# Narrow cross attention: engine order from a list schedule, and the leftover keys gathered by GpSimd before they are turned

**Profile.** One profiled execution on the slowest core, in us unless ns is written; L12 is line 12 of the kernel. 1 busy time (PEld: TensorE's weight loads), 2 busy tenths in 40 slices (PEclk: granted clock), 3 DMA queues, 4 the chain that ended last, 5 costly groups with the idle time before them and its releaser, 6 DMA issues. The chain is left out here.

```text
span 1582.5 us, 28326 instructions
## 1 busy us (share of the span) xinstructions
PE 1334.6 (84%) x10075; PEld 1045.3 (66%) x10075; DVE 1021.2 (65%) x2009; ACT 874.1 (55%) x2183; POOL 462.3 (29%) x610
## 2 busy tenths in 40 slices
PE   5899999996999999689996656888853899999975
PEld 3534444354899998568874435776652788988973
DVE  5787787545566655466679865666536677777743
ACT  5336666754656655352106645656530777777743
POOL 5312222173433334220006551000002244444420
PEclk9979999999999999799998677989976999999997
DMA  3835442000000000300003001111014566666724
GB/s 83 225 55 145 61 63 42 2 5 27 1 2 2 1 1 2 109 5 1 1 1 89 1 20 31 31 41 27 16 49 130 171 210 206 205 205 202 223 89 160
DMA packets 97968, 116.33 MB, mean 74 GB/s; under 512 B 23470, under 2 KB 83236, under 8 KB 97828
## 3 DMA queue, kind: packets, MB, share of 16 engines
q1 hardware_dynamic: 88403, 99.96, 23.9%
q0 software_dynamic: 4416, 12.06, 2.2%
q10 hardware_dynamic: 5008, 2.49, 0.6%
HBM read 88.61 MB, written 16.55 MB: 66 GB/s over the span
## 5 line engine op out<-in xcount | busy, mean ns | idle before, releaser
L827 ACT ACTIVATE sa_probs<-ps 128x512 f32<-128x512 f32 (+1 forms) x304 | 154.5, 578 | 87.0 <-PE ps L780 85.8
L851 DVE TENSOR_REDUCE sa_top<-ps 128x2 f32<-128x1024 f32 (+3 forms) x160 | 171.9, 1115 | 40.1 <-PE ps L756 25.8
L2489 PE MATMUL ps<-me_h,me_w_parts 128*128 128x256 f32 x1104 | 141.4, 288 | 18.5 <-issue 16.8
L2489 PEld LDWEIGHTS ps<-me_h,me_w_parts 128*128 128x128 f32 x1104 | 136.3, 192 | 23.4 <-issue 20.0
L3043 ACT ACTIVATE room<-ps,cx_top 128x154 f32<-128x154 f32 x256 | 97.0, 389 | 89.8 <-DVE cx_top L3107 89.8
L2503 PE MATMUL ps<-me_w_parts,me_mid 128*128 128x256 f32 x1104 | 136.5, 283 | 6.2 <-DVE me_result L2583 6.0
L2503 PEld LDWEIGHTS ps<-me_w_parts,me_mid 128*128 128x128 f32 x1104 | 132.6, 188 | 10.3 <-issue 10.3
L2553 ACT ACTIVATE me_full<-ps,me_b 128x256 f32<-128x256 f32 x184 | 94.6, 514 | 69.2 <-PE ps L2489 66.2
L2566 DVE TENSOR_TENSOR me_w_parts<-me_chunk,me_w_parts 128x1024 fp32r<-128x1024 f32 x92 | 118.1, 1285 | 17.1 <-ACT me_w_parts L2530 14.7
L2595 DVE TENSOR_TENSOR me_mid<-me_full,me_mid 128x256 fp32r<-128x256 f32 x184 | 84.4, 463 | 66.0 <-ACT me_mid L2555 61.0
L2905 POOL TENSOR_TENSOR room<-room 128x512 f32<-128x512 f32 x64 | 66.7, 1042 | 169.8 <-DVE room L3115 169.8
(11 more groups left out here) (455 smaller groups left out, 3409.5 us busy)
## 6 DMA issues: line engine op xcount, KB each, us to landing
me_chunk<-in_L_ffn_W_dram SPq DMA_DIRECT2D x92, 512.0 KB, 5.2
sa_k<-scr_k SPq DMA_DIRECT2D x48, 128.0 KB, 4.6
sa_q<-scr_q SPq DMA_DIRECT2D x96, 64.0 KB, 4.6
cn_qd<-cn_qh SPq DMA_DIRECT2D x60, 64.0 KB, 2.0
scr_q<-room SPq DMA_DIRECT2D x6, 512.0 KB, 4.8
scr_k<-room SPq DMA_DIRECT2D x6, 512.0 KB, 5.0
me_b<-in_L_ffn_b_dram SPq DMA_DIRECT2D x23, 128.0 KB, 4.7
x<-in_x_dram SPq DMA_DIRECT2D x4, 512.0 KB, 6.1
```

What stands on the lines that cost most here:

```text
L827: act.activation(probs[:, step % self.PROBS, h0:h0 + many, 0:w], src[:, :, 0:w], ACT.Exp, scale=DH ** -0.5).then_inc(exped.sem, 1)
L851: dve.tensor_reduce(top2[:, k % 2, k0 // 512, h0:h0 + many, sb % HBLK], src[:, :, 0:w], AX.X, ALU.max).then_inc(freed.sem, 1)
L2489: last = pe.matmul(ps[:, MID + n % 4, 0:RT], w[:, u % 2, 0, i, DM * k + P * b:DM * k + P * b + P], h[:, u % 2, j, k, :], start=(m == 0), s ...
```

**Old kernel.**

| | before |
|---|---|
| median of three executions | 1586.22 us (1579.69 to 1588.78) |
| profiled execution, its time / its span | 1584.22 us / 1582.5 us |
| mean granted TensorE clock | 0.929 of full speed |
| TensorE busy | 1334.6 us, 84% of the span |
| VectorE busy | 1021.2 us, 65% |
| ScalarE busy | 874.1 us, 55% |
| GpSimd busy | 462.3 us, 29% |
| exponentials of this stage (L3625) | run from 956.4 to 1138.2 us of the span |

**Reference program.**

```python
q = split_heads(x @ Wq + bq)            # x: (2, 1024, 256), normalised
k = split_heads(y @ Wk + bk)            # y: (2, 154, 192)
v = split_heads(y @ Wv + bv)
scores = einsum('bhqd,bhkd->bhqk', q, k) * (1 / sqrt(16))
weights = softmax(scores, axis=-1)
out = einsum('bhqk,bhkd->bhqd', weights, v)
out = out.transpose(0, 2, 1, 3).reshape(2, 1024, 256)
return x + (out @ Wo + bo)              # the residual is added outside
```

**Change tried.** Three things change in `CrossNarrow`. A new function `order` simulates the engines with a duration for each item of work and sorts all items by the earliest start; TensorE, ScalarE and VectorE then issue their work in that order in place of the repeating pattern. GpSimd copies the 26 leftover probabilities of each head into `rest`, at 32 columns a head, and the fifth turn becomes four transposes of 128x128 out of `rest`. The completion count of the query layout is split into one for even pairs and one for odd pairs.

```diff
+    def order(self):
+        ns, act_turns = 6, (1, 3)
+        per_head = lambda s: 2 if s in (2, 5) else 3
+        work, last = {}, {}
+        def add(item, engine, span, after):
+            kind = item[0], engine
+            work[item] = engine, span, after + ([last[kind]] if kind in last else [])
+            last[kind] = item
+        for t in range(NT):
+            for s in range(ns):
+                n = ns * t + s
+                after = [("exp",) + divmod(n - 3, ns)] if n >= 3 else []
+                if s == 0 and t % PAIR == 0 and t:
+                    after.append(("laid", t // PAIR, 0))
+                add(("scores", t, s), "PE", 0.09 * per_head(s), after)
+                add(("highest", t, s), "DVE", 0.1 + 0.155 * per_head(s), [("scores", t, s)])
+                add(("exp", t, s), "ACT", 0.06 + 0.28 * per_head(s),
+                    [("highest", t, s)] + ([("turn", t - 2, 4)] if s == 0 and t >= 2 else []))
+            add(("gather", t, 0), "POOL", 1.0, [("exp", t, ns - 1)] + ([("turn", t - 2, 4)] if t >= 2 else []))
+            for i in range(5):
+                n = 5 * t + i - 2
+                after = [("exp", t, (2, 3, 5, 6)[i] - 1) if i < 4 else ("gather", t, 0)] + ([("turned",) + divmod(n, 5)] if n >= 0 else [])
+                add(("turn", t, i), "PE", 0.42, after + ([("weigh", t - 1, 0)] if i == 0 and t else []))
+                add(("turned", t, i), "ACT" if i in act_turns else "DVE", 0.5 if i in act_turns else 0.6, [("turn", t, i)])
+            add(("weigh", t, 0), "PE", 2.35, [("turned", t, i) for i in range(5)] + ([("low_o", t - 1, 0)] if t else []))
+            add(("raw", t, 0), "ACT", 0.5, [("weigh", t, 0)])
+            add(("back", t, 0), "PE", 0.41, [("raw", t, 0)] + ([("add", t - 1, 0)] if t else []))
+            add(("normalise", t, 0), "DVE", 0.68, [("back", t, 0)] + ([("again", t - 1, 0)] if t else []))
+            add(("again", t, 0), "PE", 0.21, [("normalise", t, 0)] + ([("output", t - 1, 0)] if t else []))
+            add(("high_o", t, 0), "ACT", 0.32, [("again", t, 0)])
+            add(("low_o", t, 0), "DVE", 0.36, [("high_o", t, 0)])
+            add(("output", t, 0), "PE", 1.45, [("low_o", t, 0)])
+            add(("add", t, 0), "DVE", 0.9, [("output", t, 0)])
...
+            add(("laid", g, 0), "SP", 7.5, [("low_q", g, 0)] + behind)
+        hop = {"PE": 0.24, "DVE": 0.17, "ACT": 0.17, "SP": 0.0, "POOL": 0.3}
+        held = {"queries": 0.3, "high_q": 0.3, "high_x": 0.45, "low_x": 0.15, "raw": -0.3}
+        free, end, items = dict.fromkeys(hop, 0.0), {}, []
+        while work:
+            best = None
+            for item, (engine, span, after) in work.items():
+                if all(a in end for a in after):
+                    start = max([free[engine]] + [end[a][0] + (0.03 if end[a][1] == engine else hop[end[a][1]]) for a in after])
+                    key = start + held.get(item[0], 0.0)
+                    if best is None or key < best[0]:
+                        best = key, start, item
...
             @block.gpsimd
             def _(pool):
-                pool.memset(p[:, :, :, M:160], 0.0).then_inc(zeroed.sem, 1)
+                pool.memset(rest[:, :, :], 0.0).then_inc(zeroed.sem, 1)
...
+                    pool.wait_ge(s_exp.sem, s_exp.at(NS * t + NS))
+                    if t >= 2:
+                        pool.wait_ge(s_t.sem, s_t.at(5 * (t - 1)))
+                    pool.tensor_copy(rest[:, t % 2, :].rearrange("p (h k) -> p h k", k=VW)[:, :, 0:REST],
+                                     p[:, t % 2, :, MAIN:M]).then_inc(s_rest.sem, 1)
...
                     else:
                         for u in range(4):
-                            for j in range(4):
-                                last = pe.matmul(ps[VW * j:VW * j + VW, T_BANK + n % 2, P * u:P * u + P],
-                                                 p[:, t % 2, 4 * u + j, MAIN:MAIN + VW], c.ident[:, :], start=(u == 0),
-                                                 stop=True, skip_group_check=True)
+                            last = pe.transpose(ps[:, T_BANK + n % 2, P * u:P * u + P], rest[:, t % 2, P * u:P * u + P],
+                                                c.ident[:, :])
...
-                for t in range(-1, NT + 1):
...
+                for engine, (what, t, s) in order:
+                    if engine != "PE":
+                        continue
+                    if what == "scores":
+                        scores(t, s)
...
```

More of the change, by code:

```diff
@@ L3224, in __init__ @@
             "r_set", "bq", "scaled", "q_high", "q_low", "o_high", "o_low", "bmm", "shifted", "rooted", "inverted", "xn",
-            "x", "xh", "xl", "q", "qh", "ql", "qd", "s")}
+            "x", "xh", "xl", "q", "qh", "ql", "qd_even", "qd_odd", "s")}
     def arg(self, k):
@@ L3259, in query_copies @@
             eng.dma_start(raw(self.qd[32 * i:32 * i + 32, g % 2, :, :]).rearrange("r (m g) n -> r g m n", g=4)[:, u, :, :],
-                          raw(src[32 * u:32 * u + 32, g % 2, :, :])).then_inc(self.s["qd"].sem, 16)
+                          raw(src[32 * u:32 * u + 32, g % 2, :, :])).then_inc(self.s[("qd_even", "qd_odd")[g % 2]].sem, 16)
     def sync_queries(self, sp, g, parts):
@@ L3431, in high_q @@
         if g >= 2:
-            self.wait(act, "qd", 16 * self.NCOPY * (g - 1))
+            self.wait(act, ("qd_even", "qd_odd")[g % 2], 16 * self.NCOPY * (g // 2))
         for m in range(KD):
@@ L3462, in low_q @@
         last.then_inc(self.s["ql"].sem, 1)
+    def order(self):
[31 more added lines that the diff above has]
+            add(("add", t, 0), "DVE", 0.9, [("output", t, 0)])
+            if t >= 4:
+                add(("normal", t, 0), "DVE", 0.36, [("turn_x", t // 2 - 2, 0)] if t >= 6 else [])
+        for g in range(1, NPAIR):
+            add(("turn_x", g, 0), "PE", 0.42, [("normal", t, 0) for t in (2 * g, 2 * g + 1) if t >= 4]
+                + ([("low_q", g - 1, 0)] if g > 1 else []))
+            add(("high_x", g, 0), "ACT", 0.5, [("turn_x", g, 0)])
+            add(("low_x", g, 0), "DVE", 0.6, [("high_x", g, 0)])
+            add(("queries", g, 0), "PE", 1.45, [("low_x", g, 0)])
+            behind = [("scores", 2 * g - 3, ns - 1)] if g >= 3 else []
+            add(("high_q", g, 0), "ACT", 0.78, [("queries", g, 0)] + behind)
+            add(("low_q", g, 0), "DVE", 0.88, [("high_q", g, 0)])
+            add(("laid", g, 0), "SP", 7.5, [("low_q", g, 0)] + behind)
[10 more added lines that the diff above has]
+                        best = key, start, item
+            _, start, item = best
+            engine, span, _ = work.pop(item)
+            free[engine] = start + span
+            end[item] = start + span, engine
+            items.append((engine, item))
+        return items
@@ L3473, in run @@
         woh, wol, bb, kd, vm, vr, xn, qd = self.woh, self.wol, self.bb, self.kd, self.vm, self.vr, self.xn, self.qd
-        p = sb("p", [P, 2, H, 160])
+        p = sb("p", [P, 2, H, M])
+        rest = sb("rest", [P, 2, H * VW])
         pt = sb("pt", [P, 5, 512])
@@ L3481, in run @@
         NCOPY = self.NCOPY
-        k_set, s_s, s_x, s_xn, s_qd, shifted, rooted = (self.s[k] for k in ("k_set", "s", "x", "xn", "qd", "shifted", "rooted"))
-        zeroed, bset = c.sig("cn_zeroed"), c.sig("cn_bset")
+        k_set, s_s, s_x, s_xn, shifted, rooted = (self.s[k] for k in ("k_set", "s", "x", "xn", "shifted", "rooted"))
+        zeroed, bset, s_rest = (c.sig("cn_" + k) for k in ("zeroed", "bset", "rest"))
         s_top, s_exp, s_t, s_ta, s_td, s_o, s_raw, s_back, s_rinv, s_on, s_again, s_oh, s_ol, s_out, s_add, s_biased = (
@@ L3486, in run @@
                                          "out", "add", "biased"))
-        def ahead(t):
-            g = (t + 3) // 2
-            return g if t % 2 and g < NPAIR else None
+        order = self.order()
         def wait_turned(eng, t, i):
@@ L3507, in _ @@
             def _(pool):
-                pool.memset(p[:, :, :, M:160], 0.0).then_inc(zeroed.sem, 1)
+                pool.memset(rest[:, :, :], 0.0).then_inc(zeroed.sem, 1)
+                pool.wait_ge(zeroed.sem, zeroed.at(1))
                 pool.wait_ge(bset.sem, bset.at(1))
@@ L3522, in scores @@
                     if s == 0 and i == 0:
-                        pe.wait_ge(s_qd.sem, s_qd.at(16 * NCOPY * (g + 1)))
+                        self.wait(pe, ("qd_even", "qd_odd")[g % 2], 16 * NCOPY * (g // 2 + 1))
                     if n >= SR:
@@ L3538, in turn @@
                         wait_turned(pe, (n - 2) // 5, (n - 2) % 5)
-                    pe.wait_ge(s_exp.sem, s_exp.at(NS * t + need[min(i, 3)]))
+                    if i < 4:
+                        pe.wait_ge(s_exp.sem, s_exp.at(NS * t + need[i]))
+                    else:
+                        pe.wait_ge(s_rest.sem, s_rest.at(t + 1))
                     if i < 4:
@@ L3591, in output @@
                     last.then_inc(s_out.sem, 1)
-                scores(0, 0)
-                for t in range(-1, NT + 1):
```

(59 more changed lines are left out.)

**After the run.** New time over old: 0.9734, so faster.

The changed kernel took 1541.55 us, median of four executions (1538.28 to 1546.66), against 1583.91 us for the kernel before (1579.69 to 1588.78). The ratio is 0.9734, 95% interval 0.9692 to 0.9777: faster by 42 us. Up to 950 us of the span the two traces run alike, and the whole gain falls in the stage of the change. The exponentials of the stage ran from 957.6 to 1100.3 us, 142.7 us, where they ran from 956.4 to 1138.2 us before, 181.8 us: 39 us of the 42.

A forecast was written before the change was run, and what follows sets the result against it. The prediction took the fixed order with its hops between engines as the bound, no engine filling the stage. It summed 7.7 us (shorter turn) and 11 us (order) to 19 us, so 1567 us, range 1553 to 1582.

The forecast's parts named there:

- 11 us for the order: Whole stage: the new order closes TensorE's long pause and slow matmuls behind it in 7 pairs, 19 us at most, 11 counted.
- The wait at the projection: TensorE, before the projection in tiles computing next queries: waits 1.99 us for the output's low half, which the order can close.
- Idle time paid twice: Value matmuls behind TensorE's pause: 16 take 1.86 us instead of 1.08 us, the mark of a lower clock.
- The shorter turn, 7.7 us: TensorE's fifth turn: four transposes (0.60 us) replace 16 narrow turns (1.08 us), saving 0.48 us a tile, 7.7 us for 16.
- The gather: GpSimd's new copy of 416 columns: estimated at 1.2 us, off the path if other work fills TensorE meanwhile.
- the strongest way to end slower: Gather between last exponential and last turn not hidden by the order: 16 us longer in all, 1602 us; chance of slower 0.06.

The follow-up runs named there:

- the three slowest orders: Changed kernel with 0.5 us for every scheduled item, 1619.29 us; kernel before with two low halves later and scores one group earlier, 1597.07 us; the same with gather, 1592.38 us.

**Why the prediction was right in its direction and wrong in its size.**

**The cause.** The main cause of the 42 us is the new order of the three engines, not the shorter turn. With the new order and the 16 narrow matmuls kept, the kernel took 1549.0 us against 1585.5 us, 36.5 us less. With the gather and the four transposes in the old order it took 1584.6 us, no difference.

**What bounds the stage.** The prediction said that no engine fills the stage and that the fixed order with its hops bounds it. That was right. Taking 0.5 us a tile off TensorE in the old order changed nothing, and its longest wait ahead of the projection grew from 2.0 to 2.8 us.

**The failed step: 11 us for the order.** The prediction took one pause of TensorE, 1.99 us once in two tiles, and the slow matmuls behind it, 0.78 us, called 19 us for seven pairs the most that the order could close, and counted 11 us. The term measured 36.5 us, nearly twice that ceiling. Three things were wrong in it.

First, the gain is not confined to the tiles with that pause. The shorter tile of a pair, in which no queries are made, fell from 10.55 to 8.69 us with the order alone, and the longer one from 13.7 to 9.18 us. TensorE's waits for the low half of the output were 19.3 us in 15 tiles of the kernel before, where seven pauses of 1.99 us make 13.9 us, and are 3.1 us in the changed one.

Second, the slow work behind the pause was read in part. The 16 value matmuls took 1.86 us for 1.08 us, and the four matmuls right behind them, with the leftover keys, took 1.99 us where they take 1.16 us in the changed kernel: another 0.83 us.

Third, the ceiling rested on TensorE's busy time of 162.7 us in 200 us, as if all of it were work. With the new order and the same matmuls, from 988 to 1080 us, TensorE was busy 90.25 of 92 us and a pair took 17.87 us: 17.5 us busy a pair. Before it was 78.89 of 92 us at 24.60 us a pair: 21.1 us busy for the same work. With the old order and only two of VectorE's items, two low halves, placed later in its queue, where the granted clock was 1.00 and not 0.93, it was 18.6 us. So the extra 3.6 us a pair were no work; that much of it is the lower clock, and the rest starts and ends of matmuls that no neighbour covered, fits these figures but was not shown separately. The Trainium skill, Perfetto Trace Analysis, warns in its opening note that matmul busy time is a bad metric for how close a kernel is to its peak, because matmuls are pipelined. The two figures here agree that it is a bad metric.

**Why the new order is faster.** One part was shown by a run. In the old order VectorE stood 2.51 us for ScalarE's half of the new queries, with the next maxima behind that item in its queue; placing this item and a similar one later was worth 15.6 us (1569.95 us). (ScalarE and VectorE split the queries and the output into a high and a low part, called halves here.) The other part, some 21 us, is read from the traces and was not shown by a run of its own. At the value matmuls of the old order VectorE was idle for 3.46 us for the first turn behind them and ScalarE for 2.78 us for their result, while the next maxima stood behind the copy of that turn, although TensorE had started the scores of the first of them ahead of the value matmuls. Over the stage VectorE's waits for turns fell from 31.8 to 8.1 us, and ScalarE's for the value matmuls from 26.2 to 15.9 us. It is not that the new order computes more scores ahead: ahead of the value matmuls it has four groups of the next tile's scores, where the old one had all six and two of the tile after. Holding the new order to two groups cost 31.2 us by the medians (1572.8 us) and brought back stalls of 3.04 us on ScalarE and 2.50 us on VectorE, so work in hand over the value matmuls matters in that order; the size does not carry over to the old one.

**The wait at the projection.** The prediction named TensorE's wait for the low half of the output as what the order can close. With the projection moved behind the next scores and nothing else changed, the kernel took 1587.5 us, no difference, and TensorE waited 12.6 us in 92 us ahead of the scores, where it had waited 4.0 us. With only the two items of VectorE moved, the longest wait ahead of the projection fell from 2.0 to 0.7 us. So that wait was a consequence of VectorE's lateness, and VectorE's queue should have been read for what stood behind its own longest wait.

**Idle time paid twice.** The prediction said that behind a pause the matmuls run at a lower clock. The runs agree. In the kernel before the granted clock was 1.00 from 1057 to 1059 us, when the 1.99 us pause ended and the projection ran, and 0.58 from 1059 to 1063 us, where the slow value matmuls lie. In the stretch of 988 to 1080 us it was 0.93 before, 1.00 with the two items of VectorE moved, and 1.00 after the change; in the three slowest orders it was 0.80, 0.86 and 0.81. The Trainium skill, TensorE: Matmul & The Clock Gate, Part 1, says that the default state is throttled and activity releases it, which agrees with these figures. How much of the 42 us is the clock and how much the waits was not separated.

**The shorter turn, 7.7 us.** In the new order it measured 7.5 us by the medians of the kernels with and without it (1541.55 and 1549.0 us), 5.9 us against the kernel before beside each, and about 4 us by the beat of a pair (17.36 against 17.87 us); the intervals of the two overlap. The forecast reason, that TensorE is the tightest engine, holds only in the new order, where without the shorter turn TensorE is busy 90.25 of 92 us. In the old one the term was zero within the noise. The prediction drew that reason from rows of the old order, where it does not hold, so that the size came out near the forecast is in part luck.

**The gather.** It was estimated at 1.2 us and as hidden behind other work; the strongest way to end slower was that it would not be. It took 0.54 us, and no wait of TensorE for it stands in the trace. It did not lengthen a tile.

**What stays open.** What the 21 us beyond the two moved items consist of was not separated: the places of the maxima and of the copies of turns on VectorE, the place of the value matmuls, and many smaller moves change together. Scores, maxima and exponentials moved one group earlier in the old order made it slower (1597.1 us), partly since the first scores of a pair then waited for the query layout, so that run did not settle it. That the durations in the schedule matter was shown: with 0.5 us for every item the kernel took 1619.3 us, and TensorE stood up to 7.1 us in each pair for the layout of the queries. The completion count split into even and odd pairs was not run by itself; in the kernel before TensorE had no wait for that layout in this stage.

**What to carry to other kernels.**

With three engines at 50 to 85% and in-order queues, read for each engine what stands *behind* its longest wait, and ask of the longest uninterrupted run of one engine (here 2 us of value matmuls) whether the others have that much work ready, and not behind an item that waits for its end. Counting how far ahead the scores run does not answer that. A schedule computed from measured durations can find such an order, but it depends on those durations (equal spans lost 78 us, over half of it in waits for a slow transfer). Taking work off an engine paid here only once the order had made it the limit: the same shorter turn gave nothing before and some 4 to 7.5 us after.

**What the hardware showed that was not expected.**

GpSimd's copy of 128x416 fp32 took 0.536 us, less than its own addition of 128x256 at 0.730 us in the same stage: 1.3 ns an element of a partition against 2.9 ns. Spans on GpSimd are rough in this profile. The estimate of 1.2 us, scaled from the addition, was 2.2 times too long.

ScalarE's exponentials of 128x154 took 396 ns on average before and 408 ns after, and the longest went from 440 to 483 ns, while the three engines ran closer together. Why was not tested.

A longer pause of TensorE costs twice: after 7.1 us of waiting in the order with equal spans, four transposes took 1.05 us and projection matmuls 0.41 us each, where they take 0.60 and 0.28 us in a full stretch. The granted clock was 0.50 from 1010 to 1017 us, behind that wait, and 0.97 in the 7 us after. A shorter one, 1.99 us in the kernel before, was followed by six projection matmuls at 0.28 to 0.39 us each and only then by the slow value matmuls.
